# Attention in a macaron block: scores, values and out-products one by one, and the logarithm apart from its exp

**Profiler page.** One profiled execution on the slowest core, in us unless ns is written; L12 is line 12 of the kernel. 1 busy time (PEld: TensorE's weight loads), 2 busy tenths in 40 slices (PEclk: granted clock), 3 DMA queues, 4 the chain that ended last, 5 costly groups with the idle time before them and its releaser, 6 DMA issues.

```text
span 4826.8 us, 69256 instructions; the slowest of 8 cores (4793.6 to 4826.8 us)
## 1 busy us (share of the span) xinstructions
PE 3763.9 (78%) x20937; PEld 1583.5 (33%) x20937; DVE 2826.6 (59%) x3465; ACT 2157.9 (45%) x3286; POOL 431.5 (9%) x883
## 2 busy tenths in 40 slices
PE   1377777853432988878858999999999899979997
PEld 0133333320100444434423333333333333334443
DVE  2132222200005777777748877777878777649998
ACT  2133323200001434434447777777777777423333
POOL 1000000000001111111100000000000000013333
PEclk7688888875555999999979999999999999989999
DMA  9999999999999254544373668668668668563332
GB/s 283 245 321 326 325 331 322 336 336 340 330 292 211 96 149 143 145 153 131 123 171 130 225 227 298 250 227 294 246 242 302 219 239 310 158 137 128 135 123 105
DMA packets 216851, 1098.40 MB, mean 228 GB/s; under 512 B 18984, under 2 KB 72288, under 8 KB 107952
## 3 DMA queue, kind: packets, MB, share of 16 engines
q1 hardware_dynamic: 177024, 995.33, 59.2%
q0 software_dynamic: 34864, 65.08, 8.9%
q10 hardware_dynamic: 4608, 33.56, 2.0%
HBM read 949.26 MB, written 226.49 MB: 244 GB/s over the span
## 4 chain that ended last, share of the span: by engine, by line
PE 45%; DMA 29%; DVE 12%; ACT 5%; issue 5%; another core or an unknown queue 2%; POOL 1%; SPq 1%; DVEq 0%; ACTq 0%; POOLq 0%
PE pg L1885 10%; PE pS L2005 8%; PE pM L1990 8%; PE pO L2019 8%; DMA stg<-d2w 6%; DMA stg<-d1w 5%; PE pA L1855 4%; PE pj L1958 4%; DMA sg<-sgd 3%; DMA sgd<-sg 2%; DMA stgb<-d1bf 2%; DVE bst L1481 2%; DMA win<-d1bf 2%; DMA stgb<-d2bf 2%; DMA win<-d2bf 2%
## 5 line engine op out<-in xcount | busy, mean ns | idle before, releaser
L1294 ACT ACTIVATE pP<-pS 128x512 bf16<-128x512 f32 x2048 | 1094.8, 595 | 418.0 <-PE pS L2005 349.3
L1661 DVE TENSOR_TENSOR acc<-acc,pP 128x1024 f32<-128x1024 f32 x768 | 939.0, 1223 | 231.8 <-ACT pP L1294 201.5
L2005 PE MATMUL pS<-qr,kr 128*128 128x512 bf16 x2048 | 652.9, 389 | 122.2 <-ACT pP L1294 81.0
L2019 PE MATMUL pO<-pP,vr 128*128 128x512 bf16 x2048 | 623.6, 387 | 1.1 <-DMA vr<-vd 0.5
L1990 PE MATMUL pM<-wbig,encT 128*128 128x512 bf16 x2048 | 604.5, 387 | 18.5 <-DVE encT L1675 14.4
L1885 PE MATMUL pg<-wbig,xfm 128*128 128x512 bf16 x2048 | 504.1, 403 | 42.7 <-DMA wbig<-gw 41.8
L1885 PE MATMUL pg<-wbig,xf 128*128 128x512 bf16 x2048 | 470.3, 383 | 25.6 <-DMA wbig<-gw 25.6
L1958 PE MATMUL pj<-wbig,xf 128*128 128x512 bf16 x2048 | 478.1, 394 | 1.1 <-DVE xf L1583 1.1
L1409 DVE CAST win<-stg 128x2048 bf16<-128x2048 f32 x72 | 88.9, 1235 | 487.4 <-DMA stg<-d2w 226.5
L2005 PEld LDWEIGHTS pS<-qr,kr 128*128 128x128 bf16 x2048 | 181.5, 99 | 476.0 <-issue 336.1
L1137 ACT ACTIVATE win<-stg 128x2048 bf16<-128x2048 f32 x72 | 137.5, 1909 | 422.5 <-DMA stg<-d2w 187.0
(11 more groups left out here) (214 smaller groups left out, 3950.3 us busy)
## 6 DMA issues: line engine op xcount, KB each, us to landing
win<-d1bf SPq DMA_DIRECT2D x192, 1024.0 KB, 7.9
win<-d2bf SPq DMA_DIRECT2D x164, 1024.0 KB, 9.1
stg<-d1w SPq DMA_DIRECT2D x64, 1024.0 KB, 22.0
stg<-d2w SPq DMA_DIRECT2D x64, 1024.0 KB, 21.8
xt<-x ACTq DMA_DIRECT2D x32, 1024.0 KB, 12.4
d1bf<-win SPq DMA_DIRECT2D x32, 1024.0 KB, 24.5
d2bf<-win SPq DMA_DIRECT2D x32, 1024.0 KB, 24.7
stgb<-d1bf SPq DMA_DIRECT2D x32, 1024.0 KB, 17.1
```

Source lines behind the costliest of these rows:

```text
L1294: e.activation(pP[:, J % 4, i * 512:(i + 1) * 512], pS[kt % 3][:, :], AF.Exp, bias=-EXP_SHIFT, scale=1.0).then_inc(a_ex, 1)
L1661: e.tensor_tensor(acc[:, :], acc[:, :], pP[:, J % 4, :], ALU.add).then_inc(v_acc, 1)
L2005: e.matmul(pS[kt % 3][:, :], kr[:, sl, i * 128:(i + 1) * 128], qr[:, sl, :, h, :], start=True, stop=True).then_inc(p_s, 1)
L2019: q = e.matmul(pO[u % 2][:, :], vr[:, sl, kt, :], pP[:, J % 4, i * 512:(i + 1) * 512], start=(kt == 0), stop=(kt == TT - 1))
```

**Starting point.**

| | us |
|---|---|
| time, median of 3 runs | 4834.86 (4834.74 to 5120.64) |
| profiled execution, its own time | 4827.86 |
| its span, slowest core (core 7) | 4826.8 |
| spans of the other cores | 4793.6 to 4822.1 |
| PE / DVE / ACT / POOL busy | 3763.9 / 2826.6 / 2157.9 / 431.5 |
| granted TensorE clock, mean of core 7 | 0.881 |

**Reference program.**

```python
x = x + 0.5 * ffn(layernorm(x))
h = layernorm(x)
q, k, v = rope(rms_norm(h @ q_kernel)), rope(rms_norm(h @ k_kernel)), h @ v_kernel
probs = softmax(q / sqrt(128) @ k.T)            # over 2048 keys, no mask
x = x + (probs @ v) @ out_kernel
x = x + 0.5 * ffn(layernorm(x))
# ffn: the last token goes through agg_w, 4 steps of (2048 -> 8192, gelu, 8192 -> 2048) and bc_w;
# out = layernorm(x + sigmoid(x @ gate_w) * that_row)
```

**Change tried.** On TensorE a pair is issued as score, value, out-product, score, value, out-product, where it was two scores, two values, two out-products. Each value matmul waits for its own exp, each first out-product of a block for its own head. On ScalarE the logarithm stays behind the exps of pair 5 of a unit, and its exp goes behind those of pair 6. The number of matmuls and activations stays.

```diff
--- before.py
+++ after.py
@@ -1273,13 +1273,15 @@
                         empty_qk(n - 1)
 
             def attend():
-                def invert(u):
+                def log_sum(u):
 
                     e.wait_ge(p_sum, u + 1)
                     if u:
                         e.wait_ge(a_rc, u)
                         e.wait_ge(v_enc, u)
                     e.activation(rc[:, :], pM[u % 2][:, :], AF.Ln).then_inc(a_ls, 1)
+
+                def invert(u):
                     e.wait_ge(a_ls, u + 1)
                     e.activation(rc[:, :], rc[:, :], AF.Exp, scale=-1.0).then_inc(a_rc, 1)
 
@@ -1294,9 +1296,12 @@
                         e.activation(pP[:, J % 4, i * 512:(i + 1) * 512], pS[kt % 3][:, :], AF.Exp,
                                      bias=-EXP_SHIFT, scale=1.0).then_inc(a_ex, 1)
                     if J % 8 == 5 and J >= 8:
+                        log_sum(J // 8 - 1)
+                    if J % 8 == 6 and J >= 8:
                         invert(J // 8 - 1)
                     if J >= CHAIN_FROM:
                         next(chain, None)
+                log_sum(NU - 1)
                 invert(NU - 1)
                 for _ in chain:
                     pass
@@ -1973,23 +1978,23 @@
                         turn_qk(n - 1)
                 turn_qk(NT - 1)
 
-            def project_out(i, j):
+            def project_out(i, j, half):
 
                 b, r = divmod(i, 16)
                 c, t = divmod(r, 4) if b == NB - 1 else (r % 4, r // 4)
                 t = TILES[t]
+                kk = 2 * j + half
                 if r == 0:
-                    e.wait_ge(v_enc, b * 16 + 2 * j + 2)
-                if j == 0 and i == 0:
+                    e.wait_ge(v_enc, b * 16 + kk + 1)
+                if kk == 0 and i == 0:
                     e.wait_ge(d_wb, 16)
-                if j == 0 and i >= 2:
+                if kk == 0 and i >= 2:
                     e.wait_ge(v_op, i - 1)
-                if j == 0:
+                if kk == 0:
                     e.wait_ge(a_rc, min(i + 15, NU))
-                for kk in (2 * j, 2 * j + 1):
-                    q = e.matmul(pM[i % 2][:, :], encT[:, b % 2, kk, t * 128:(t + 1) * 128],
-                                 wbig[:, kk, c * 512:(c + 1) * 512], start=(kk == 0), stop=(kk == NH - 1))
-                if j == 7:
+                q = e.matmul(pM[i % 2][:, :], encT[:, b % 2, kk, t * 128:(t + 1) * 128],
+                             wbig[:, kk, c * 512:(c + 1) * 512], start=(kk == 0), stop=(kk == NH - 1))
+                if kk == NH - 1:
                     q.then_inc(p_op, 1)
 
             def attend():
@@ -2005,20 +2010,20 @@
                     e.matmul(pS[kt % 3][:, :], kr[:, sl, i * 128:(i + 1) * 128], qr[:, sl, :, h, :],
                              start=True, stop=True).then_inc(p_s, 1)
 
-                def values(J):
+                def values(J, i):
                     u, j = divmod(J, 8)
                     g, h = divmod(u, 4)
                     sl = g % 2
-                    if j == 0 and h == 0:
+                    kt = 2 * j + i
+                    if kt == 0 and h == 0:
                         e.wait_ge(d_v[sl], 16 * (g // 2 + 1))
-                    if j == 0 and u >= 2:
+                    if kt == 0 and u >= 2:
                         e.wait_ge(v_enc, u - 1)
-                    e.wait_ge(a_ex, 2 * J + 2)
-                    for i in range(2):
-                        kt = 2 * j + i
-                        q = e.matmul(pO[u % 2][:, :], vr[:, sl, kt, :], pP[:, J % 4, i * 512:(i + 1) * 512],
-                                     start=(kt == 0), stop=(kt == TT - 1))
-                    q.then_inc(p_pv, 1)
+                    e.wait_ge(a_ex, 2 * J + i + 1)
+                    q = e.matmul(pO[u % 2][:, :], vr[:, sl, kt, :], pP[:, J % 4, i * 512:(i + 1) * 512],
+                                 start=(kt == 0), stop=(kt == TT - 1))
+                    if i == 1:
+                        q.then_inc(p_pv, 1)
 
                 def key_sum(u):
                     e.wait_ge(v_acc, (u + 1) * 8)
@@ -2032,18 +2037,19 @@
                 chain = thought(1)
                 for J in range(NJ):
                     u, j = divmod(J, 8)
-                    scores(2 * J)
-                    scores(2 * J + 1)
-                    if J >= LAG:
-                        values(J - LAG)
-                    if j == 4 and u:
-                        key_sum(u - 1)
-                    if u >= NH:
-                        project_out(u - NH, j)
+                    for i in range(2):
+                        scores(2 * J + i)
+                        if J >= LAG:
+                            values(J - LAG, i)
+                        if j == 4 and u and i == 0:
+                            key_sum(u - 1)
+                        if u >= NH:
+                            project_out(u - NH, j, i)
                     if J >= CHAIN_FROM:
                         next(chain, None)
                 for J in range(NJ - LAG, NJ):
-                    values(J)
+                    for i in range(2):
+                        values(J, i)
                 key_sum(NU - 1)
                 for _ in chain:
                     pass
@@ -2062,8 +2068,8 @@
 
                 rows = spread(1, bsel4)
                 for i in range(16):
-                    for j in range(8):
-                        project_out(NU - NH + i, j)
+                    for kk in range(NH):
+                        project_out(NU - NH + i, kk // 2, kk % 2)
                     if i == 1:
                         e.wait_ge(phase, 15)
                     elif 2 <= i < 10:
```

**Outcome.** The kernel now needs 0.67% less time.

The kernel takes 4807.15 us after the change (median of 6 runs, 4797.5 to 5107.28) and 4837.73 us before it, measured beside it (6 runs, 4831.21 to 5166.53). The ratio is 0.9933, 95% interval 0.9915 to 0.9950: faster by 0.7%, 24 to 41 us. The forecast was 4805 us. Both samples have runs near 5100 us in which a die had a lower clock; the ratio leaves them out.

The account below looks back on a forecast made before the run. TensorE was taken to bound attention's later stage, with ScalarE mostly waiting for scores. Terms -25 - 6 - 8 + 8 gave about -30 us, from 4834.9 to 4805 us; range 4775 to 4838.

Parts of the forecast that it names:

- Short waits: Scores waiting in attention's later stage: 25 us from 0.24 us in 104 units, plus 8 of another 18 us, would go.
- the second term: Of 18 us in which scores waited for exps away from table changes, 8 us were expected to go.
- Room at the gelus: At 16 table changes around a gelu, one-by-one scores leave the tightest score's exp 0.4 us more room: about 6 us won.
- A later reciprocal: At a block's first chunk, TensorE's 6 waits for the last head's normalised values grow by about 8 us.
- The first 16 units: Attention's units without out-products, held by VectorE's sums and ScalarE, were expected to gain nothing to 5 us.
- The way to the other side: Short delays already hidden; later reciprocal holds block changes and VectorE's release of exps' buffers: 15 us net loss, 4850 us.

**Why the prediction came out right, and where its steps were off.**

The main cause of the gain is that ScalarE no longer holds up a score outside the gelus. Before the change it ran the logarithm and the exp of the reciprocal in one piece of 1.24 us; exps came late, and TensorE stood before the second score of a pair, whose PSUM bank was still unread. In the stage with out-products scores waited for exps 56 times before (61.8 us on core 7) and 16 times after (34.8 us). That part is 27 us of waits, short ones and gelus together, and some 6 us of delay that the waits don't show; TensorE's clock adds 8 to 11 us, and other waits took some 6 us back. Attention got 39.8 us shorter as a mean of the eight cores, the whole kernel about 32 us (ratio 0.9933, 0.9915 to 0.9950). With the exp of the reciprocal left out of the kernel before, attention was 27.5 us shorter; with it left out of the kernel after, 0.1 us longer. So the change took all that leaving out the exp would have brought. The forecast, 30 us, came close, and in part by luck: its terms were off in both directions, and it had none for the clock.

- **Short waits, forecast 25 + 8 us.** The forecast had two terms for them: 0.24 us in each of 104 units, read from a weight load that had stood idle for 0.36 us, and 8 us out of some 18 us in which scores visibly waited for exps. The first was mis-sized. Weight loads run about 0.22 us ahead of their matmuls (3115.83 and 3116.05 us for one score), and one that is a little late costs the matmul next to nothing: the later stage of core 7 had 30 score loads that stood 0.36 us, and their matmuls started 0.05 us late. The cost lay in 38 loads that had stood 0.7 to 1.5 us, mostly 1.01 us, whose matmuls started 0.70 us late. Those are the visible waits of the second term, 40 with 20.9 us. A wait shown as 0.55 us was a delay of 0.70 us, so with 0.15 us more for each they come to about 27 us. After the change all of them are gone, not 8 of 18 us. So 27 us stood where 33 were forecast, and it lay in the waits of which the forecast let only 8 us go.
- **Room at the gelus, forecast 6 us.** Sixteen times in that stage ScalarE loads a table, makes a gelu of the small feed-forward chain and loads the exps' table again, while a score waits for over 2 us. The sixteen waits went from 40.9 to 34.8 us, 6.1 us less. The 40 us that the forecast laid on them was right. With TensorE's order changed alone they also summed to 34.8 us, with ScalarE's split alone to 40.9 us, so this part comes from the order. The Trainium skill, "ScalarE: Activation LUTs", section "What ACT_TABLE_LOAD costs", gives about 1283 ns for a table load and 2.66 us with a drain for a switch of sets. The loads here took 1283 ns; the drain doesn't show, as before one gelu the exps ended at 3140.28, the load began at 3140.30 and the gelu at 3141.59 us, and the measurement decides. The same page, section "Table sets: the hidden batching unit", says that one set holds both logarithm and exp; the trace agrees, with table loads only around gelus.
- **A later reciprocal, forecast 8 us of loss.** The forecast held that TensorE's waits for the last head at the change of a block grow by the pair by which the reciprocal comes later. This failed: the waits for the last head were 14.4 us before and 13.9 us after. VectorE normalises a head only after its sum for pair 6, and that sum started at 3112.67 us and ended after the reciprocal, which was ready at 3113.00. The pair of lateness was hidden. Some loss came elsewhere: the key sum's matmul waited 6.4 us for its bank in place of 3.0 us, and value matmuls 5.1 us in place of 0.4 us over all of attention, mostly in the first 16 units, which didn't get longer by it.
- **The first 16 units of block and head, which have no out-products, forecast nothing to 5 us.** They took 208.1 us before and 207.7 us after.
- **The sum.** In the stage with out-products the mean core gained 39.4 us. TensorE's waits there, of all kinds, fell from 89.1 to 68.0 us, 21 us. The 0.15 us by which each of 40 late scores was later than its wait shows add 6 us. The rest is mostly TensorE's clock, for which the forecast had no term: it stood at its lower level, 0.50, for 52.9 us before and for 30.7 us after (clock records of the traces, mean of eight cores). At half speed that is worth up to 11 us; the matmuls of 512 columns that started 0.43 us apart sum to 42.7 and 25.9 us, which gives 8 us. Together that is 35 to 38 of the 39.4 us. The cores bear it out: on core 7 the lower level fell from 64.8 to 23.9 us, worth 20 us, and the stage got 49.6 us shorter; on core 0 it was 37.5 us both times and the stage got 31.1 us shorter. In the total some 8 us are missing again: attention began 11 us later in the trace after, and such starts differ by tens of us between the runs of this study. In that trace four cores (0, 1, 4 and 5) also stood at a granted clock of 0.81 for 126 to 275 us between 506 and 937 us, which no core did in the trace before; that this made attention start later is not shown.
- **Which half of the change did it.** With ScalarE's split alone attention was 30.6 us shorter, with TensorE's order alone 19.1 us, with both 39.8 us. The delays explain it: the common long hold of a score's load was 1.01 us, the new order gives 0.39 us more room and the split takes 0.6 to 0.7 us from ScalarE's run. With the order alone 34 loads still stood 0.62 us, with the split alone 28 stood 0.31 us; with both none is left beyond what any load stands.
- **The way to the other side.** The forecast named a later reciprocal as what could make the kernel slower. It wasn't, at one pair. With the exp behind one more pair the whole gain was lost: attention took 1707.9 us in place of 1661.5, and 74 first out-products waited 37.6 us for the reciprocal. They write into the bank that the key sum had used, and wait there for the exp although only the logarithm reads that bank. With that wait put on the logarithm 27.8 of the 46.4 us came back; the other 18.6 us are longer waits and up to 8 us of the lower clock.

**What to carry to other kernels.**

Where two engines hand banks to each other in turn, compare the longest stretch in which the reader does something else with the room of the tightest bank: a stretch that exceeds it is paid each time, one that fits costs nothing, and past that point less work brings nothing more. To cut such a stretch in two is worth as much as to remove the work, if the result still comes in time for whoever waits for it; look at each wait on it, since one pair later can cost more than the cut had won. Count the clock as well: here a fifth to a quarter of the gain of the stage came from fewer stretches at the lower level. Size a stall by the start of the matmul that was late, not by the idle time of its weight load.

**What the runs showed of the hardware.**

Weight loads run ahead, and that hides small holds: a score's weights were loaded at 3115.83 us and its matmul began at 3116.05 us, while the out-product before it still ran. The Trainium skill, "TensorE: Matmul & The Clock Gate", section "Architectural detail: the array is 16× 32×32, not 1× 128×128", says that TensorE can pull weight loads ahead of running matmuls, and the trace agrees.

Waits and the clock go together. In the stage with out-products of the eight cores before the change, the granted clock fell to 0.50 in 122 stretches, and 121 of them began within a few us of the end of a TensorE wait that had lasted over 1.5 us; after the change it was 70 of 71. Not each such wait is followed by one. Of the 128 waits around a gelu 86 were before the change, and 45 after it, when they were 0.38 us shorter. With TensorE's order changed alone, 71 of 128 equally short waits were. So fewer and shorter waits came with fewer stretches at the lower clock, but no run isolates what decides it for a single wait.

Before the change, one gelu's wait of 2.45 us was followed by some 3.3 us (granted clock 0.50 from 3144.8 to 3148.2 us, 1.00 on either side) in which matmuls of 512 columns started 0.43 us apart in place of 0.216 us, the 1.2 GHz level in place of 2.4 GHz (TensorE's timeline, core 7; a row of two matmuls lasts 1.06 us there and 0.59 us after it):

```profile
3144.24 0.38 PE L2005 MATMUL pS<-qr,kr 128*128 128x512 bf16 x1 [2.45 <-ACT pP L1294]
3144.46 0.71 PE L2019 MATMUL pO<-pP,vr 128*128 128x512 bf16 x2
3144.97 1.06 PE L1990 MATMUL pM<-wbig,encT 128*128 128x512 bf16 x2
...
3147.10 1.06 PE L2019 MATMUL pO<-pP,vr 128*128 128x512 bf16 x2
3147.95 0.73 PE L1990 MATMUL pM<-wbig,encT 128*128 128x512 bf16 x2
3148.52 0.59 PE L2005 MATMUL pS<-qr,kr 128*128 128x512 bf16 x2
```

After the change the wait at the corresponding gelu was 2.07 us, and the matmuls behind it stayed 0.216 us apart:

```profile
3138.48 0.38 PE L2010 MATMUL pS<-qr,kr 128*128 128x512 bf16 x1 [2.07 <-ACT pP L1296]
3138.69 0.38 PE L2023 MATMUL pO<-pP,vr 128*128 128x512 bf16 x1
3138.91 0.38 PE L1995 MATMUL pM<-wbig,encT 128*128 128x512 bf16 x1
```

Whether the shorter wait kept the clock up there, or it would have stayed up in any case, no run isolates.
